# Token embedding, routing and stage starts in a five-stage fp32 network: weight products ahead of the rows, one-step-earlier sort, early tile loads

## What was changed

The weight loads of `embed` go over two queues (rows 0 to 127 of each matrix by ScalarE, the rest by SyncE), with a semaphore for each pair of matrices, and all five pieces of weight products stand ahead of the rows. VectorE and TensorE wait on the gathers and the shifted copies themselves. In `attend_linear` ranks, counts and sort are moved about a step earlier and the scatter's lag is 13; around the last normalization one step scatters nothing and the next scatters two. GpSimd's closing wait for the scatters goes; SyncE waits for them, and issues the loads of the first three tiles still in this block. In `experts` b2 is issued by ScalarE, and ScalarE runs a one-column Gelu at the start (in `attend` a one-column Exp). At the start of `attend` adding and statistics of a sequence come before the normalization of the one before. All blocks are opened with `no_gpsimd_drain=True`, and the wait for the zero fill moves from `fold_trace` to the head of `attend_linear`'s loads.

```diff
     early_loads = (
-        (center[:, 0, :], A["center"][0:DA, :]), (center[0:DB, 1, :], A["center"][DA:D, :]),
-        (ws[:, 0, :], A["ws"][0:DA, :]), (ws[0:DB, 1, :], A["ws"][DA:D, :]),
-        (wvt_b[:, 0, :], A["wv_t"][0:DA, :]), (wvt_b[0:DB, 1, :], A["wv_t"][DA:D, :]),
-        (wot[:, 0, :], A["w_out"][0:DA, :]), (wot[0:DB, 1, :], A["w_out"][DA:D, :]),
-        (wq[:, 0, :], A["wq_t"][0:DA, :]), (wq[0:DB, 1, :], A["wq_t"][DA:D, :]),
-        (wk[:, 0, :], A["wk_t"][0:DA, :]), (wk[0:DB, 1, :], A["wk_t"][DA:D, :]),
-        (lt[:, 0, :], A["ln_t"][0:DA, :]), (lt[0:DB, 1, :], A["ln_t"][DA:D, :]),
-        (wpt[:, 0, :], A["w_proj_t"][0:DA, :]), (wpt[0:DB, 1, :], A["w_proj_t"][DA:D, :]),
+        ((center, A["center"]), (ws, A["ws"])), ((wvt_b, A["wv_t"]), (wot, A["w_out"])),
+        ((wq, A["wq_t"]), (wk, A["wk_t"])), ((lt, A["ln_t"]), (wpt, A["w_proj_t"])),
     )
 ...
-    EARLY, LATE = 16 * len(early_loads), 16 * len(late_loads)
+    EARLY, LATE = 16 * 4, 16 * len(late_loads)
 ...
+    def row_landed(eng, s):
+
+        eng.wait_ge(tok_dma[s % 4], 16 * (s // 4 + 1))
+
+    with nc.Block(no_gpsimd_drain=True) as block:
         @block.sync
         def _(sp):
             sp.dma_start(k.ids, A["ids"]).then_inc(ids_in, 16)
             sp.dma_start(k.ident, A["ident"]).then_inc(ident_in, 16)
-
-            for s in range(SEQS):
-                sp.wait_ge(tok_dma[s % 4], 16 * (s // 4 + 1))
-                sp.sem_inc(landed, 1)
-                g = s // PAIR
-                if s % 2 == 0 and (s - FIRST_LOAD) // 2 in range(len(late_loads)):
-                    dst, src = late_loads[(s - FIRST_LOAD) // 2]
+            for pair, landed in zip(early_loads, k.early_in):
+                for dst, src in pair:
+                    sp.dma_start(dst[0:DB, 1, :], src[DA:D, :]).then_inc(landed, 16)
+            for g in range(SEQS // PAIR):
+                here = slice(PAIR * g, PAIR * (g + 1))
+                row_landed(sp, PAIR * g)
+                row_landed(sp, PAIR * g + 1)
+                wait(sp, shift_dma[g % 4], 16 * (g // 4))
+                sp.dma_start(tok2[0:S - 2, here, :], tok[2:S, here, :]).then_inc(shift_dma[g % 4], 16)
+                if g - 2 in range(len(late_loads)):
+                    dst, src = late_loads[g - 2]
                     sp.dma_start(dst, src).then_inc(k.small_in, 16)
-                if s % PAIR == PAIR - 1:
-                    sp.dma_start(tok2[0:S - 2, PAIR * g:PAIR * (g + 1), :], tok[2:S, PAIR * g:PAIR * (g + 1), :]
-                                 ).then_inc(shift_dma[g % 2], 16)
 ...
-                    wait(pool, landed, s - 3)
+                    wait(pool, tok_dma[s % 4], 16 * (s // 4))
 ...
-
-            for i in range(3):
-                piece(i)
+            pe.wait_ge(k.early_in[0], EARLY)
+            two(bank[4][:, 0:EXPERTS], center, ws, slice(0, DA))
+            two(bank[4][0:DB, EXPERTS:2 * EXPERTS], center, ws, slice(DA, D), of_weights)
+            pe.wait_ge(k.early_in[1], EARLY)
+            pe.wait_ge(weights_out, 1)
+            for h in range(PAIR0):
+                two(bank[5][:, EXPERTS * h:EXPERTS * (h + 1)], wot, wc, slice(P * h, P * (h + 1)))
+            two(bank[5][:, 4 * EXPERTS:5 * EXPERTS], wvt_b, wc, slice(0, DA))
+            two(bank[5][0:DB1, 5 * EXPERTS:6 * EXPERTS], wvt_b, wc, slice(DA, D + 1), of_weights)
+            pe.wait_ge(k.early_in[2], EARLY)
+            two(bank[2][:, 0:D + 1], wq, wk, slice(0, DA))
+            two(bank[3][0:DB1, 0:D + 1], wq, wk, slice(DA, D + 1), of_weights)
+            pe.wait_ge(k.early_in[3], EARLY)
+            pe.wait_ge(weights_out, 2)
+            for h in range(PAIR0):
+                at = (D + 1) * (h % 2)
+                two(bank[4 + h // 2][:, at:at + D + 1], wpt, lt, slice(P * h, P * (h + 1)),
+                    of_weights if h == PAIR0 - 1 else None)
+            pe.wait_ge(weights_out, 3)
+            two(bank[2][:, :], lt, wpt, slice(0, DA))
+            two(bank[3][0:DB1, :], lt, wpt, slice(DA, D + 1), of_weights)
 ...
-                pe.wait_ge(shifted, t)
+                g = (t - 1) // PAIR
+                pe.wait_ge(shift_dma[g % 4], 16 * (g // 4 + 1))
 ...
-            for dst, src in early_loads:
-                act.dma_start(dst, src).then_inc(k.fold_in, 16)
-            for i in range(3):
+            for pair, landed in zip(early_loads, k.early_in):
+                for dst, src in pair:
+                    act.dma_start(dst[:, 0, :], src[0:DA, :]).then_inc(landed, 16)
+            for i in range(5):
                 piece(i)
 ...
         sp.wait_ge(filled, 16 * EXPERTS)
+        sp.wait_ge(did, TILES_KNOWN)
+        sp.wait_ge(k.scattered, 16 * SEQS)
+        for t in range(3):
+            row = sp.value_load(k.tile_row[0:1, t:t + 1], min_val=0, max_val=SLOTS - P)
+            sp.dma_start(k.xr[:, t, :], k.sorted_x[bass.ds(row, P), :]).then_inc(k.x_dma[t], 16)
 ...
-        act.wait_ge(did, 2)
+        act.wait_ge(did, SHIFTED)
 ...
+        assert count[0] == TILES_KNOWN
+        then(dve.tensor_reduce(mx, lg, X, ALU.max))
+        then(dve.tensor_tensor(low, lg, mx.unsqueeze(2).to_broadcast([P, SEQS, EXPERTS]), ALU.subtract))
+        assert count[0] == SHIFTED
 ...
-    SCATTER_LAG = 14
+    SCATTER_LAG = 13
+    LAST_NORM = SEQS + 5
 ...
+            sp.wait_ge(k.zero_filled, 16)
 ...
-                if live(t, SCATTER_LAG, SEQS):
-                    s = t - SCATTER_LAG
+                here = {LAST_NORM - 1: (), LAST_NORM: (t - 1, t)}.get(t, (t,))
+                for s in (i - SCATTER_LAG for i in here if live(i, SCATTER_LAG, SEQS)):
                     pool.wait_ge(sorting, SORTS * (s // GS + 1) + 1)
                     pool.wait_ge(written, s + 1)
                     pool.indirect_dma_start(k.sorted_x, bass.IndirectOffsetOnAxis(k.slot[:, s:s + 1], 0),
                                             e2[:, s, :], None).then_inc(scattered, 16)
-            pool.wait_ge(scattered, 16 * SEQS)
 ...
-                if j == 0 and live(blk, 3, GROUPS):
-                    pe.wait_ge(chosen, CHOICES * (blk - 2) + 1)
-                    wait(pe, sorting, SORTS * (blk - 3))
-                    wait(pe, counted, blk - 3)
-                    flat = k.one[:, (blk - 3) * GS:(blk - 2) * GS, :].rearrange("p s e -> p (s e)")
+                if j == 3 and live(blk, 2, GROUPS):
+                    g = blk - 2
+                    pe.wait_ge(chosen, CHOICES * (g + 1) + 1)
+                    wait(pe, sorting, SORTS * g)
+                    wait(pe, counted, g)
 ...
+                if j == 3 and live(blk, 2, GROUPS):
+                    g = blk - 2
+                    act.wait_ge(ranked, g + 1)
+                    act.wait_ge(sorting, SORTS * g + 1)
+                    act.copy(totals[:, :, 0], k.rooms if isinstance(g, int) and g == 0 else k.ends[:, :, GS])
+                    act.copy(totals[:, :, 1:GS + 1],
+                             bank[7][:, GS * EXPERTS:2 * GS * EXPERTS].rearrange("p (s e) -> p e s", s=GS)
+                             ).then_inc(counted, 1)
 ...
+                if live(t, 7, SEQS):
+                    s, r = t - 7, (j - 1) % 4
+                    dve.wait_ge(rstd, s + 7)
+                    dve.scalar_tensor_tensor(k.logits[:, s, :], HL[:, s, D:DL], rs[:, 1, r, :], k.bs,
+                                             ALU.mult, ALU.add).then_inc(scored, 1)
+                if j == 2 and live(blk, 2, GROUPS):
                     choose(blk - 2)
-                if j == 1 and live(blk, 3, GROUPS):
+                if j == 0 and live(blk, 3, GROUPS):
                     sort(blk - 3)
 ...
+    with nc.Block(no_gpsimd_drain=True) as block:
         @block.sync
         def _(sp):
-            sp.dma_start(b2, A["b2_e"].partition_broadcast(P)).then_inc(b2_in, 16)
             for t, j, b in steps(sp, TILES, 1, 3):
-                if live(t, 0, TILES):
+                if live(t, 0, TILES, 3):
 ...
+            act.dma_start(b2, A["b2_e"].partition_broadcast(P)).then_inc(b2_in, 16)
+            act.activation(warm, k.half_neg, ACT.Gelu)
 ...
+            act.activation(warm, k.half_neg, ACT.Exp)
 ...
+            def add_expert(q):
+
+                if isinstance(q, int):
+                    dve.wait_ge(y_dma[y_part(q)], y_all(y_part(q)))
+                dve.scalar_tensor_tensor(H[:, q, :], y[:, q, :], k.pmax[:, qa_col(q)], H[:, q, :],
+                                         ALU.mult, ALU.add).then_inc(hy, 1)
+
+            def statistics(q, r):
+
+                dve.wait_ge(hy, q + 1)
+                dve.sem_inc(k.paced)
+                dve.bn_stats(st[:, 0, r, :], H[:, q, :]).then_inc(ln3[0], 1)
+
+            def spread(q, r):
+
+                dve.wait_ge(ln3[0], q + 1)
+                dve.sem_inc(k.paced)
+                dve.bn_aggr(mv[:, 0, r, :], st[:, 0, r, :]).then_inc(ln3[1], 1)
 ...
+                qa, ra = seq_ahead(g, c, 0)
+                lead = isinstance(n, int) and n < 0
```

(124 more changed lines are left out.)

## The program it belongs to

```python
h = L0_tok(x)                    # gather 4096 rows of 192 from wte, layernorm, a "trace" (Q^T V over all rows), products
h = h + L0_attn(layernorm(h))    # linear attention with a decay mask, 32 sequences of 128
h = h + L0_ffn(layernorm(h))     # top-1 of 8 experts: softmax(logits), argmax, gelu(x W1 + b1) W2 + b2, times prob_max
h = h + L1_attn(layernorm(h))    # softmax attention, 16 heads, 32 x 128 rows
h = h + L1_ffn(layernorm(h))     # dense gelu ffn plus 3 low-rank experts, top 2
```

## The kernel as it stood

| | |
|---|---|
| median of 3 runs | 1091.98 us (1091.64 to 1093.81) |
| profiled execution | 1092.47 us, span 1090.6 us |
| PE busy | 995.2 us (91%) |
| DVE busy | 619.1 us (57%) |
| ACT busy | 594.5 us (55%) |
| POOL busy | 268.1 us (25%) |
| mean granted clock | 0.959 of full |

### Its profile

The page is one execution under the profiler, slowest core; times in us unless marked ns, Lnnn a source line. Parts: engine busy times, 40 slices in busy tenths (PEclk is TensorE's granted clock), DMA queues, the critical chain, the costliest instruction groups (busy, mean ns, idle before and its releaser), DMA issues. The chain is left out here.

```text
span 1090.6 us, 24923 instructions
## 1 busy us (share of the span) xinstructions
PE 995.2 (91%) x7474; PEld 899.9 (83%) x7475; DVE 619.1 (57%) x1652; ACT 594.5 (55%) x2079; POOL 268.1 (25%) x487
## 2 busy tenths in 40 slices
PE   4989999448999999499999999999999999769998
PEld 3778988448999998488888888888888988549997
DVE  2434666613111111377777777777777776576675
ACT  1324444223434343277777777777777777565562
POOL 6522455617000000356321212122121211100000
PEclk9999999859999999699999999999999999879999
DMA  7459300171111110012000000000000000000001
GB/s 183 112 187 313 96 29 28 53 202 33 41 42 41 40 40 26 18 34 56 16 2 1 0 0 0 0 0 0 0 0 0 0 1 2 1 1 30 26 26 37
DMA packets 37373, 46.70 MB, mean 43 GB/s; under 512 B 5220, under 2 KB 33086, under 8 KB 36546
## 3 DMA queue, kind: packets, MB, share of 16 engines
q1 hardware_dynamic: 24722, 30.76, 9.4%
q0 software_dynamic: 4608, 9.44, 3.2%
q10 hardware_dynamic: 7984, 5.76, 1.7%
HBM read 28.11 MB, written 14.75 MB: 39 GB/s over the span
## 5 line engine op out<-in xcount | busy, mean ns | idle before, releaser
L1204 ACT ACTIVATE wz_a<-bank,attend_free 128x128 f32<-128x128 f32 x512 | 181.4, 367 | 121.7 <-DVE attend_free L1250 120.1
L1131 PE MATMUL bank<-tokens_turned,wz_high_and_b 128*128 128x256 f32 x384 | 108.2, 282 | 0.7 <-ACT tokens_turned L1222 0.7
L1133 PE MATMUL bank<-tokens_turned,wz_low 128*128 128x256 f32 x384 | 108.8, 283 | 0.0
L1132 PE MATMUL bank<-tokens_turned,wz_high_and_b 128*128 128x256 f32 x384 | 108.2, 282 | 0.0
L1134 PE MATMUL bank<-tokens_turned,wz_high_and_b 128*128 128x256 f32 x384 | 108.1, 281 | 0.0
L1135 PE MATMUL bank<-tokens_turned,wz_high_and_b 128*128 128x256 f32 x384 | 107.4, 280 | 0.0
L1204 ACT ACTIVATION_READ_ACCUMULATOR wz_a<-bank,attend_free 128x1 f32 x512 | 104.3, 204 | 0.0
L937 ACT ACTIVATE turned<-bank 128x384 f32<-128x384 f32 x78 | 37.4, 491 | 119.9 <-PE bank L908 119.9
L907 PE MATMUL bank<-turned 128*128 128x128 f32 x468 | 94.8, 285 | 4.6 <-issue 2.7
L1078 POOL TENSOR_TENSOR attend_free<-attend_free,keep 128x1 f32<-128x1 f32 x64 | 12.1, 190 | 350.0 <-DVE attend_free L1332 350.0
L1284 DVE TENSOR_TENSOR z<-bank,z 64x512 fp32r<-64x512 f32 x64 | 43.8, 684 | 90.7 <-ACT z L1217 90.7
(11 more groups left out here) (306 smaller groups left out, 2816.5 us busy)
## 6 DMA issues: line engine op xcount, KB each, us to landing
wide<-in_w_e SPq DMA_DIRECT2D x4, 1152.0 KB
sorted_x<-wide SPq DMA_DIRECT2D x1, 3744.0 KB, 12.4
turned<-sorted_x SPq DMA_DIRECT2D x39, 96.0 KB, 1.9
sorted_y<-turned ACTq DMA_DIRECT2D x39, 96.0 KB, 1.6
wide<-in_w_e SPq DMA_DIRECT2D x4, 768.0 KB
out<-forward_free SPq DMA_DIRECT2D x32, 96.0 KB, 1.6
keep<-rows SPq DMA_DIRECT2D x16, 189.0 KB
wz_a<-in_wz SPq DMA_DIRECT2D x1, 1632.0 KB, 7.4
```

Source lines behind the costliest of these rows:

```text
L1131: pe.matmul(o, wz[:, 0, m], src[:, AH, :], start=True, stop=False)
L1132: pe.matmul(o, wz[:, 0, m], src[:, AL, :], start=False, stop=False)
L1133: pe.matmul(o, wz_low[:, m], src[:, AH, :], start=False, stop=False)
L1204: ins = act.activation(probs[:, par, a, :], bank[i][:, S * p:S * (p + 1)], ACT.Exp, bias=neg[:, par, a:a + 1], accum_out=sums[:, par, a:a ...
```

## A guess before measuring

Nine tenths of the span was taken as untouched TensorE work, leaving gains only at the start and stage joints: embed -1.5, scatters -1.3, joint -0.5, attend -2.0, drains and table -0.7; sum -6.0, giving 1086.0 us, range 1081.5 to 1090.5.

## Measured

New time over old: 1.0102, so slower.

| | median us | lowest to highest |
|---|---|---|
| kernel before | 1091.64 | 1090.4 to 1093.81 |
| changed kernel | 1101.89 | 1099.82 to 1109.08 |
| ratio | 1.0102 | 95% interval 1.008 to 1.0125 |

The changed kernel is 10.2 us slower.

What follows compares the result with a forecast made beforehand.

Steps and rivals of the forecast that it cites:

- the other way: Embed and experts: wz asked for with b2, b2 lands 4 us later, rows start 4 us later; 1094 us; slower 0.08.
- The five groups of weight products: Embed: TensorE starts at about 4 us, five pieces take about 23 us, rows start near 27 instead of 26.
- GpSimd's third norm: Embed: the norm at 31.85 us, after 5.15 us idle, comes 1 us earlier.
- the steady pace: Embed: GpSimd's gathers pace what follows; next norm 7.6 us later, a steady period even with a piece between.
- That VectorE and TensorE wait on the DMAs themselves: Embed: doing without SyncE's relaying saves 0.5 us, part of embed's -1.5.
- From last scatter to first weight copy: Joint to experts: of 5.4 us from last scatter to b2's issue, drain goes, three loads come in: -0.5 us.
- One scatter fewer at the end: End of linear stage: the last eight scatters run back to back, 1.26 us each; one fewer is left: -1.3 us.
- Earlier statistics in the attention: Start of attend: the second sequence's statistics, which the first's split stood behind, come about 2 us earlier: -2.0 us.
- GpSimd's drains and the early table of ScalarE: Block joints and attend: other drains and the Exp table, an estimate: -0.7 us.

## Afterwards

### Why the prediction was wrong

The prediction said 1086.0 us, 6 less than before; the kernel took 1101.9, 10.2 more. The main cause is the place of two groups of weight products. With these two put back behind rows 4 and 8 and all else left as changed, the kernel took 1091.5 us, 10.45 less; with the same move made alone in the kernel before, it took 1104.1, 12.7 more than that. The second cause is the joint of b2 and wz (b2 is the experts' output bias, which VectorE waits for ahead of its first weight copy; wz, 3.3 MB, are weights of the next stage): with wz asked for after b2 has landed, the changed kernel took 1096.8 us, 5.2 less. With both mended it took 1086.2, 0.9952 of before (0.9932 to 0.9972). The forecast of 1086 is met only by that other kernel, and there by chance: its embedding ends 9.1 us earlier, where 1.5 were forecast, and its linear stage is 4.6 us longer, where nothing was.

Stretch by stretch the forecast was missed by 4.1 us in the embedding (-1.5 said, +2.6 measured), by 5.1 in the linear stage (nothing said), by 1.1 at its scatters and by 8.0 from the last scatter to the experts' first weight copy. It had named the other way, b2 and the rows' start each 4 us later, which gave 1094; both came, with 6.75 and 6.7 us, where it gave a slower kernel a chance of 0.08.

- **The five groups of weight products would take 23 us, since the clock would rise on the way, and rows would start near 27 us: wrong, and what the main cause comes from.** They took 28 us, from 5.66 to 33.69, at about half speed to the end. The last two took 7.5 and 7.8 us; in the kernel before, behind rows, they ran at full speed in 4.1 and 4.0. Of the 6.7 us that the rows started later than forecast, 1.7 are the start of TensorE at 5.66 instead of 4, 1.2 a second wait for a load (w_out), and 3.8 the clock (without their waits the five take 26.8 us at half speed, not 23). In every profile the first transpose at full speed stood 2.9 to 5.0 us behind the first row's: row work from 26.0, full speed from 31.0 us before; 33.7 and 37.1 in the changed kernel; 18.0 and 22.9 with the two groups put back; 40.9 and 45.9 with all five ahead in the old kernel, after 27 us of weight products almost without a pause. The load on the DMA engines is not what held the speed down: in that last kernel their share was 0.01 or less from 32 to 44 us.
- **GpSimd's third norm (rows 9 to 12) would come 1 us earlier, at a steady pace that a group of weight products among the rows does not touch: wrong.** It came at 39.0 us instead of 31.85. VectorE normalizes into four buffers, and TensorE has to take the first rows out of them, before GpSimd gets the statistics of rows 9 to 12. VectorE idled for 14.7 us until the first row's products were done. So the rows' start sets the gathers' pace, and the 11.9 us that GpSimd then idled are the price. The 7.6 us from one norm to the next, which the forecast took for the steady pace, held 1.35 us of waiting: without it they are 6.3 us (27.03 to 33.34 with the groups put back). There both groups stood among the rows and GpSimd had no wait for VectorE, so that a group costs it nothing was right for rows that start early.
- **That VectorE and TensorE wait on the DMAs themselves, and no longer for SyncE to pass the news on, is worth 0.5 us: not isolated; the loads' part was put at nothing.** With the groups in their old place the new loads and waits end the embedding at 61.45 us instead of 70.49, 9.0 earlier; the first row started 8.0 earlier there. How much of it the direct waits alone bring was not measured. The change had this gain and spent it on the place of the two groups.
- **From last scatter to first weight copy 0.5 us less: wrong by about 8 (+7.5 measured).** The weight copy is VectorE's, of the first expert's weights. That the weight copy hangs on b2 and not on the tiles' rows was read rightly, and so was the danger: b2 and wz together, said to cost 4 us. It cost 6.75: b2 landed after 10.6 us instead of 4.0. The early tile loads took the tiles off SyncE's queue, and what had kept wz 3.7 us behind b2 was just those loads. That ScalarE's queue asked for b2 does not matter: alone on the way it came in 4.3 us by the same queue. The Trainium skill, DMA: Bandwidth & Descriptors, section "Issuing engines are not separate DMA queues", says that transfers which ScalarE, SyncE or GpSimd start all run on the same 16 DMA engines and interleave; the traces agree (b2 from ScalarE's queue, 10.6 us beside wz from SyncE's).
- **One scatter fewer at the end, 1.3 us less: wrong.** Nine scatters follow the last norm, before and after; the step that scatters none is followed by one that scatters two. From last norm to last scatter: 11.78 us before, 11.58 after. Putting the whole order of the linear stage back, on top of the two mended places, left the time at 1086.1 and that stretch at 11.6.
- **Earlier statistics in the attention bring 2.0 us: right in the mechanism, 1.5 measured** (10.88 to 9.34 us from the stage's start to its first transposes).
- **GpSimd's drains and the early table of ScalarE, an estimate of 0.7 less: not isolated, and nothing shows.** From the last scatter to the ask for b2 it became 0.8 us longer, with the three tile loads ahead of the barrier; from the embedding's last product to the linear stage's first it took 11.9 us instead of 11.3. From the attention's first transposes to the end it took 639.3 to 641.1 us in the profiles with the change, and 642.1 and 640.0 in two without this part of it.
- **Not foreseen: the linear stage is 3.5 to 4.6 us longer** from first product to last norm in five of the profiles of changed kernels (132.2 to 133.3 us against 128.7), each time with a granted clock of 0.50 in its first steps; with the groups of weight products alone moved in the old kernel it was 131.3 with 0.53. Where the stage began without a fall (the changed kernel with wz later, whose falls lay at 52 to 56 and 64 to 72 us), it took 129.6. An estimate from the windows, TensorE's busy time in each 4 us times the share of the clock that it lacked, gives 4.7 to 4.8 us lost in the stage in four of the five, 3.5 in the fifth, 3.6 with the groups moved in the old kernel, 0.2 with wz later and 0.0 before: the lower clock accounts for nearly all of it. This eats part of the 9 us that the embedding gains in the mended kernels. Why the clock falls there is open. In the window of 4 us in which the stage starts TensorE was busy for 2.0 to 2.6 us where the fall followed, but for 2.4 also where none did. With a single profile of the kernel before it is open too whether the fall belongs to the change; that the order of the work in the stage is not the cause is shown.

### What to carry to other kernels

Work put ahead of a pipeline "while nothing else can run" is free only if it ends before the pipeline's first input; compute its length at the lower clock, as the trace shows like products there, and not at the speed that they have in mid-kernel. When a load is moved away, look at what stood behind it in its queue: it may now start earlier, and share the DMA engines with the one transfer that the next stage waits for. And a period between two events of a paced engine is its own pace only if it did not idle in between.

### What the runs showed of the hardware

- TensorE's busy time did not by itself bring the higher clock: about 27 us of float32 weight products, nearly back to back, ran at about half the speed of mid-kernel (1.97 us against 1.07 for a pair of 512 columns), and the first transpose at full speed stood 2.9 to 5.0 us behind the first one of all, in all eight profiles. The windows show a granted clock of 1.00 (the third number from the end) all that time; first two of the changed kernel, with TensorE at half speed and then mostly at full speed, then one of the old kernel with all five groups ahead of the rows, at half speed with the DMA engines idle:

```profile
28.00:32.00 4.00, 4.00 (x5) 0.89 (x6) 0.00 (x0) 0.00 (x0) 0.00 (x0) 1.00 0.56 152
...
36.00:40.00 4.00, 4.00 (x26) 3.52 (x25) 2.84 (x12) 1.70 (x8) 0.91 (x2) 1.00 0.02 6
...
36.00:40.00 4.00, 4.00 (x6) 0.58 (x4) 0.00 (x0) 0.00 (x0) 0.00 (x0) 1.00 0.00 0
```

At the start of this kernel the clock has to be read from the durations of like matmuls (0.42 us against 0.27 for a 128 x 128 transpose), not from that column.
- A 768 KB load took 3.8 to 4.3 us in the five profiles where 3.3 MB (wz) were asked for 3.7 to 4.3 us behind it, and 9.5 to 10.8 us in the three where another engine's queue asked for them in the same microsecond; wz_a, a part of wz, took 6.9 to 7.9 us in the five and 9.2 to 10.4 in the three.
